# Tiles that end with their expert's last row, zero rows ahead of each region, and a first tile at the third position

### What does this kernel compute?

```python
x = x + xattn(ctx, ctx, layernorm(x), ssm_kernel, D, 8)
# xattn: kv = k_i * v_j per head, y = causal convolution of kv along the sequence + kv * D,
#        out_j = sum over i of y_ij * q_i
x = x + ffn(layernorm(x), router_w, Wa, Wb)
# ffn: softmax of the router's logits, the two largest, rw divided by their sum
for e in range(8):
    out = out + combine[:, e, None] * (x @ Wa[e] @ Wb[e])
```

### What was edited?

Each expert's region now begins with one block of 128 zero rows, and the rows behind it. An expert's tiles are laid so that the last one ends with its last row; the first one may reach back into the zero rows. The places of the zero blocks are therefore known when the program is built: 16 in front of the regions and 7 spare ones. They are written two per slot from slot 2 to slot 13, where before the 7 spare ones were written in slot 2 and eight for each group, at places read from the table, in the slot before the group opens (18 and 30). The table has no list of ends any more; a group's opening waits for the table as such. Its steps are changed so that tiles start from `offset`, the end less 128 times the number of tiles, and finding the outputs takes three steps and not five. A group's first tile comes at the third position of the slot in which it opens (in slot 19) and not at the first; as tiles keep their order, each later one moves by one A position.

```diff
-TAB, YTAB = 13, 18
+TAB, YTAB = 13, 16
+ZERO_BLOCKS = [base + e * (n + 1) for base, n in zip(WBASE, WINDOWS) for e in range(E)] + list(range(SPARE, SPARE + E - 1))
...
-                fresh = t if t < NT and opens(window_of_tile(t)) <= s else None
+                fresh = t if t < NT and (opens(window_of_tile(t)), 2) <= (s, p) else None
...
-            def clear_rows(win, e):
-
-                if e == 0:
-                    sp.wait_ge(s_tab, YTAB * win + TAB)
-                    ends[win] = loaded(mybir.EngineType.SP, table[0:1, win % 2, 0:E], ROWS - P)
-                sp.dma_start(sorted_x[bass.ds(ends[win][e], P), :].rearrange("p (n c) -> p n c", n=NB), no_row).then_inc(s_zero, 16)
+            def clear_rows(block):
+                if block == 0:
+                    sp.wait_ge(s_set, 2)
+                at_row = ZERO_BLOCKS[block] * P
+                sp.dma_start(sorted_x[at_row:at_row + P, :].rearrange("p (n c) -> p n c", n=NB), no_row).then_inc(s_zero, 16)
...
-                sp.wait_ge(s_zero, 16 * (E - 1 + E * (win + 1)))
+                sp.wait_ge(s_zero, 16 * len(ZERO_BLOCKS))
+                sp.wait_ge(s_tab, YTAB * win + TAB)
...
-                if s == 2:
-                    sp.wait_ge(s_set, 2)
-                    for k in range(E - 1):
-                        sp.dma_start(sorted_x[(SPARE + k) * P:(SPARE + k + 1) * P, :].rearrange("p (n c) -> p n c", n=NB), no_row).then_inc(s_zero, 16)
+                for block in range(2 * (s - 2), 2 * (s - 2) + 2):
+                    if 0 <= block < len(ZERO_BLOCKS):
+                        clear_rows(block)
...
-                    for win in range(NW):
-                        if s == opens(win) - 1 and p < E // 2:
-                            clear_rows(win, 2 * p)
-                            clear_rows(win, 2 * p + 1)
...
-                if k == 0:
-                    ins = nc.vector.tensor_copy(out[:, 0:E], ends[0:1])
...
+                    ins = nc.vector.scalar_tensor_tensor(offset, upto_e, -float(P), ends_sb[:], ALU.mult, ALU.add)
                 elif k == 5:
-                    ins = nc.vector.scalar_tensor_tensor(jump[0:1], count[0:1], -float(P), cst[0:1, K_JUMP + win * E:K_JUMP + (win + 1) * E], ALU.mult, ALU.add)
+                    ins = nc.vector.tensor_tensor(jump[0:1], offset[0:1, 1:E + 1], offset[0:1, 0:E], ALU.subtract)
...
-        regions = WBASE[i] + np.arange(E) * (n + 1)
+        regions = WBASE[i] + np.arange(E) * (n + 1) + 1
```

More of the change, by code:

```diff
@@ L75 @@
 K_TRIL = K_THR + E * sum(WINDOWS)
-K_JUMP = K_TRIL + E * E
-K_BASE = K_JUMP + NW * E
-K_K = K_BASE + NW * E
+K_K = K_TRIL + (E + 1) * E
 K_ROW = K_K + MAXT
@@ L288, in build @@
         scaled, ex = sb("scaled", [P, 2, QUAD]), sb("ex", [P, 2, QUAD])
-        full = sb("full", [P, E * max(E, max(WINDOWS))])
-        of_e, ends_sb = sb("of_e", [P, 4, E]), sb("ends_sb", [P, E])
-        upto = full[:, 0:E * E]
+        full = sb("full", [P, E * max(E + 1, max(WINDOWS))])
+        of_e, ends_sb = sb("of_e", [P, 4, E + 1]), sb("ends_sb", [P, E + 1])
+        upto = full[:, 0:(E + 1) * E]
         passed = sb("passed", [P, MAXT * E])
         of_k = sb("of_k", [P, 2, MAXT])
-        table = sb("table", [1, 2, E + 2 * MAXT], I32)
+        table = sb("table", [1, 2, 2 * MAXT], I32)
         xg = sb("xg", [P, TR, L])
@@ L368, in chunk_of @@
         def chunk_of(kind, win, k, n):
-            lo = E + kind * MAXT + k
+            lo = kind * MAXT + k
             return table[0:1, win % 2, lo:lo + n]
@@ L373, in _ @@
         def _(sp):
-            rows, ends = {}, {}
+            rows = {}
             no_row = zeros[:].unsqueeze(1).to_broadcast([P, NB, P])
@@ L557, in _ @@
             nc.gpsimd.memset(rstd1[:, 0:1], 1.0).then_inc(s_set, 1)
-            pool.wait_ge(s_set, 3)
+            nc.gpsimd.memset(ends_sb[:, E:E + 1], float(SPARE * P)).then_inc(s_set, 1)
+            pool.wait_ge(s_set, 4)
             power(shift1[:, 0:1], rstd1[:, 0:1], s_set)
-            pool.wait_ge(s_set, 4)
+            pool.wait_ge(s_set, 5)
             scale1(0, 1, 1)
@@ L1286, in keep_ends @@
                     dve.wait_ge(s_tab, YTAB * win)
-                nc.vector.tensor_copy(ends_sb[:], m_ps[:, 64:64 + E]).then_inc(s_tab, 1)
+                nc.vector.tensor_copy(ends_sb[:, 0:E], m_ps[:, 64:64 + E]).then_inc(s_tab, 1)
             def make_table(win, k):
@@ L1292, in make_table @@
                 thr = K_THR + E * FIRST[win]
-                ends = ends_sb[:]
+                ends = ends_sb[:, 0:E]
                 out = table[0:1, win % 2]
-                count, upto_e, jump = (of_e[:, i] for i in range(3))
+                count, upto_e, offset, jump = of_e[:, 0, 0:E], of_e[:, 1], of_e[:, 2], of_e[:, 3, 0:E]
                 some = full[:, 0:E * n].rearrange("o (e j) -> o e j", j=n)
@@ L1300, in make_table @@
                 if k == 0:
-                    ins = nc.vector.tensor_copy(out[:, 0:E], ends[0:1])
-                elif k == 1:
                     ins = nc.vector.tensor_tensor(some, ends.unsqueeze(2).to_broadcast([P, E, n]),
                                                   cst[:, thr:thr + E * n].rearrange("o (e j) -> o e j", j=n), ALU.is_gt)
+                elif k == 1:
+                    ins = nc.vector.tensor_reduce(count, some, AX_X, ALU.add)
                 elif k == 2:
-                    ins = nc.vector.tensor_reduce(count, some, AX_X, ALU.add)
+                    ins = nc.vector.tensor_tensor(upto.rearrange("o (a b) -> o a b", b=E), count.unsqueeze(1).to_broadcast([P, E + 1, E]),
+                                                  cst[:, K_TRIL:K_TRIL + (E + 1) * E].rearrange("o (a b) -> o a b", b=E), ALU.mult)
                 elif k == 3:
-                    ins = nc.vector.tensor_tensor(upto.rearrange("o (a b) -> o a b", b=E), count.unsqueeze(1).to_broadcast([P, E, E]),
-                                                  cst[:, K_TRIL:K_TRIL + E * E].rearrange("o (a b) -> o a b", b=E), ALU.mult)
+                    ins = nc.vector.tensor_reduce(upto_e, upto.rearrange("o (a b) -> o a b", b=E), AX_X, ALU.add)
                 elif k == 4:
-                    ins = nc.vector.tensor_reduce(upto_e, upto.rearrange("o (a b) -> o a b", b=E), AX_X, ALU.add)
+                    if win == 0:
+                        dve.wait_ge(s_set, 4)
+                    ins = nc.vector.scalar_tensor_tensor(offset, upto_e, -float(P), ends_sb[:], ALU.mult, ALU.add)
                 elif k == 5:
-                    ins = nc.vector.scalar_tensor_tensor(jump[0:1], count[0:1], -float(P), cst[0:1, K_JUMP + win * E:K_JUMP + (win + 1) * E], ALU.mult, ALU.add)
+                    ins = nc.vector.tensor_tensor(jump[0:1], offset[0:1, 1:E + 1], offset[0:1, 0:E], ALU.subtract)
                 elif k == 6:
-                    ins = nc.vector.tensor_tensor(over, ks.unsqueeze(2).to_broadcast([1, tiles, E]), upto_e[0:1].unsqueeze(1).to_broadcast([1, tiles, E]), ALU.is_ge)
+                    ins = nc.vector.tensor_tensor(over, ks.unsqueeze(2).to_broadcast([1, tiles, E]), upto_e[0:1, 0:E].unsqueeze(1).to_broadcast([1, tiles, E]), ALU.is_ge)
                 elif k == 7:
@@ L1322, in make_table @@
                 elif k == 10:
-                    ins = nc.vector.scalar_tensor_tensor(out[:, E:E + tiles], of_k[0:1, 1, 0:tiles], float(WBASE[win] * P),
-                                                         cst[0:1, K_ROW:K_ROW + tiles], ALU.add, ALU.add)
+                    ins = nc.vector.scalar_tensor_tensor(out[:, 0:tiles], of_k[0:1, 1, 0:tiles], offset[0:1, 0:1], cst[0:1, K_ROW:K_ROW + tiles],
+                                                         ALU.add, ALU.add)
                 else:
-                    ins = nc.vector.tensor_scalar(out[:, E + MAXT:E + MAXT + tiles], of_k[0:1, 0, 0:tiles], float(E - 1), float(L), ALU.min, ALU.mult)
+                    ins = nc.vector.tensor_scalar(out[:, MAXT:MAXT + tiles], of_k[0:1, 0, 0:tiles], float(E - 1), float(L), ALU.min, ALU.mult)
                 ins.then_inc(s_tab, 1)
             def find_outputs(win, k):
-                n = WINDOWS[win]
-                count, upto_e, moved = of_e[:, 0], of_e[:, 1], of_e[:, 3]
+                n, offset = WINDOWS[win], of_e[:, 2, 0:E]
                 chosen = passed[:, 0:2 * n * E].rearrange("p (k i e) -> p k i e", k=2, e=E)
@@ L1337, in find_outputs @@
                 if k == 0:
-                    ins = nc.vector.tensor_tensor(moved, upto_e, count, ALU.subtract)
+                    ins = nc.vector.tensor_tensor(chosen, masks[:, :, 0:n, :], offset.unsqueeze(1).unsqueeze(1).to_broadcast([P, 2, n, E]), ALU.mult)
                 elif k == 1:
[L1340 to L1343, removed]
                     ins = nc.vector.tensor_reduce(back, chosen, AX_X, ALU.add)
@@ L1346, in find_outputs @@
                     dve.wait_ge(s_slot, last_head(win) // QUAD + 1)
-                    ins = nc.vector.tensor_tensor(out_of[:, :, hs], back, slot_of[:, :, hs], ALU.add)
```

(7 more changed lines are left out.)

### What does the profiler show before the change?

How to read it: one execution, slowest core, us unless ns; L and a number is a source line. 1 busy time by engine, 2 the same in 40 slices (tenths; PEclk the granted TensorE clock), 3 DMA queues, 4 the chain that set the end, 5 groups by cost and what they waited for, 6 DMA issues and landing times.

```text
span 674.0 us, 11007 instructions
## 1 busy us (share of the span) xinstructions
PE 633.1 (94%) x3260; PEld 481.7 (71%) x3260; DVE 498.3 (74%) x1079; ACT 336.5 (50%) x877; POOL 199.7 (30%) x188
## 2 busy tenths in 40 slices
PE   4999998998999998699999999999999899999994
PEld 3787786876778776587888787787877666765441
DVE  3899998998999999588788887778884343700147
ACT  4565455554554545356557555545444755653000
POOL 1002164065146228200611034101600477000760
PEclk9999999999999999799999999999999999999998
DMA  7465567347326337644665447444683699875683
GB/s 245 144 181 159 153 184 240 125 140 269 113 88 221 126 115 223 210 132 139 218 188 153 140 140 250 132 121 140 223 246 110 201 367 368 284 265 227 196 279 141
DMA packets 85688, 127.98 MB, mean 190 GB/s; under 512 B 8000, under 2 KB 40384, under 8 KB 85632
## 3 DMA queue, kind: packets, MB, share of 16 engines
q1 hardware_dynamic: 76672, 97.92, 46.0%
q0 software_dynamic: 8960, 29.37, 12.2%
HBM read 79.73 MB, written 47.53 MB: 189 GB/s over the span
## 4 chain that ended last, share of the span: by engine, by line
PE 66%; DVE 16%; DMA 7%; issue 6%; SPq 3%; ACT 0%; DVEq 0%; ACTq 0%
PE y L805 23%; PE h_ps L874 9%; PE o_ps L894 8%; PE xg_ps L855 4%; PE y L946 4%; PE y L919 4%; DVE weighted L1130 4%; DMA weighted<-in_x_turned_dram 3%; PE m_ps L829 3%; DMA xg<-sorted_rows 3%; DVE weighted L1125 2%; DVE weighted L1113 2%; PE xg_ps L805 2%; PE t_ps L779 2%; PE o_ps L805 2%
## 5 line engine op out<-in xcount | busy, mean ns | idle before, releaser
L805 PE MATMUL y<-pair,toep 128*128 128x256 f32 (+1 forms) x904 | 240.2, 407 | 0.5 <-DMA toep<-padded_taps 0.5
L805 PEld LDWEIGHTS y<-pair,toep 128*128 128x128 f32 x904 | 165.1, 193 | 34.9 <-DMA toep<-padded_taps 0.9
L511 POOL TENSOR_TENSOR rstd<-ve,minus_half 128x2 f32<-128x2 f32 (+2 forms) x26 | 26.9, 1035 | 299.8 <-DVE ve L1042 299.7
L874 PEld LDWEIGHTS h_ps<-wa,xg_turned 128*128 128x128 f32 x560 | 71.6, 193 | 30.3 <-issue 28.6
L536 POOL DMA_INDIRECT sorted_rows<-xn,slot_of x56 | 75.5, 1348 | 26.3 <-issue 14.9
L654 ACT COPY xg_turned<-xg_ps 128x512 f32<-128x512 f32 x70 | 41.2, 588 | 73.0 <-PE xg_ps L855 72.3
L874 PE MATMUL h_ps<-wa,xg_turned 128*128 x560 | 76.8, 281 | 0.3 <-ACT xg_turned L654 0.2
L1113 DVE TENSOR_TENSOR weighted<-y,qs 128x320 f32<-128x320 f32 x78 | 38.3, 491 | 49.7 <-PE y L805 49.3
L894 PE MATMUL o_ps<-wb,hidden_turned 128*128 x140 | 72.8, 601 | 0.8 <-ACT hidden_turned L666 0.8
L1130 DVE TENSOR_TENSOR weighted<-weighted 128x768 f32<-128x768 f32 x64 | 61.3, 957 | 10.0 <-issue 6.0
L1125 DVE TENSOR_TENSOR weighted<-weighted 128x768 f32<-128x768 f32 x64 | 61.3, 957 | 1.5 <-ACT weighted L592 1.1
(11 more groups left out here) (146 smaller groups left out, 1036.9 us busy)
## 6 DMA issues: line engine op xcount, KB each, us to landing
xg<-sorted_rows SPq DMA_DIRECT2D x70, 256.0 KB, 3.6
outputs<-yo SPq DMA_DIRECT2D x70, 256.0 KB, 3.3
c_in<-in_c_t_dram SPq DMA_DIRECT2D x32, 352.0 KB, 4.8
x<-in_x_t_dram SPq DMA_DIRECT2D x32, 256.0 KB, 5.1
toep<-padded_taps SPq DMA_DIRECT2D x32, 256.0 KB, 4.3
weighted<-in_x_turned_dram SPq DMA_DIRECT2D x32, 256.0 KB, 3.3
out_dram<-x SPq DMA_DIRECT2D x32, 256.0 KB, 2.8
sorted_rows<-zeros SPq DMA_DIRECT2D x23, 256.0 KB, 4.1
```

Of the source, the lines that this page charges most:

```text
L511: nc.gpsimd.tensor_tensor(out, base, minus_half[:, 0:n], ALU.pow).then_inc(done, 1)
L805: product = pe.matmul(unit_ps[bank_of(no)][:, 0:hi - lo], toep[:, h % 2, (r - n) * P:(r - n + 1) * P], pair[:, h % 2, n, lo:hi], start=(n ...
L874: product = pe.matmul(h_ps[:, 0:RANK], xgt[:, n * P:(n + 1) * P], wa_flat[:, bass.ds(offsets[t] + n * RANK, RANK)], start=(n == 0), stop=( ...
```

### How long did it take before?

| | before |
|---|---|
| median of 3 runs | 674.99 us |
| the profiled execution | 675.76 us, span 674.0 us |
| TensorE matmuls busy | 633.1 us (94%) |
| VectorE busy | 498.3 us (74%) |
| ScalarE busy | 336.5 us (50%) |
| GpSimd busy | 199.7 us (30%) |
| mean granted TensorE clock | 0.991 of full speed |
| DMA | 127.98 MB, mean 190 GB/s |
| writes of zero rows | 23, 256 KB each, 4.1 us median from issue to landing |
| loads of turned x | 32, 256 KB each, 3.3 us median |
| chain that ended last | PE 66%, VectorE 16%, DMA 7%, issue 6%, SyncE's queue 3% |

### What happened to the run time?

Faster: a run takes 0.83% less time than it did.

The kernel after takes 668.6 us (median of 8 runs, 665.44 to 670.75) against 674.5 us of the kernel before in the same comparison (8 runs, 673.17 to 675.51): a ratio of 0.9917, 95% interval 0.9893 to 0.9941. It is 5.9 us faster. In a second comparison, on the chip that ran the first four experiments, the same kernel had 668.97 us against 673.18 us, 0.9929 (0.9906 to 0.9952).

What follows compares the result with a forecast made beforehand. Bounds: TensorE's 5.3 us stall at the first group's opening, and slot 2's zero writes ahead of the turned x. Sum: 675.0 - 5.3 - 3 + 4 = 670.7, said as 670.2 us for fewer table steps; range 665.5 to 674.0 us.

Steps and rivals of the forecast that it cites:

- The stall of 5.3 us goes in whole: Opening of the first group, slot 19: TensorE's whole wait before its first tile should go, 5.3 us.
- the opening of the second group: Where the second group opens: TensorE has no stall there to give back.
- The rows are asked for at about 267 us: SyncE's queue before the first tile: rows requested at about 267 us, landing near 270 us after a 2.73 us fetch.
- Two parts for one stall: First group's opening: zero writes leave the chain and TensorE asks two positions later; together they remove 5.3 us, counted once.
- The tile moved out of slot 19 gives nothing: The tile leaving slot 19 is done after the convolutions, where TensorE is full: no cost and no gain.
- Two zero writes in slot 2 in place of seven give 3 us: Slot 2: the load of the turned x starts behind fewer zero writes, freeing some 3 us.
- Early writes cost 4 us: Slots 3 to 13: about 1 us in each of three slots with scattered rows, 1 us for the others.
- The two steps less in the table give half a microsecond: Table on VectorE: two small steps fewer per group, taking the forecast from 670.7 to 670.2 us.
- The way to 680 us: Early zero writes delay the turned x in nearly all eleven slots by some 1.2 us, 13 in all; slower: chance 0.10.

Runs made afterwards that it cites:

- the first four experiments: Kernel before with only tile order changed, 669.78 us; kernel after with first position, 671.37, with zero writes in quiet slots, 666.81, and unchanged, 668.97.

### Why was the prediction right?

The prediction was 670.2 us, 4.3 us of the 674.5 faster; measured were 668.6 us. The main cause of the gain is the opening of the first expert group in slot 19: TensorE had stood still 5.33 us there for rows whose fetch was queued behind eight zero writes, and then worked for about 4 us at the lower clock. Without the zero writes in that chain the stretch around it is 7.16 us shorter (38.66 us before, 31.50 us with the writes moved early and the tile order unchanged, the same tiles in both). With the writes moved to slots in which no rows are scattered and the tile order unchanged, the whole kernel took 666.99 us against 674.5.

Below, a slot's interval runs from its four transposes of the attention's result to those of the next slot, on TensorE.

- **The stall of 5.3 us goes in whole: right.** The wait for the first tile's rows was 0 in the trace of the kernel after, and also with the zero writes moved and the tile left at the first position. As forecast, the opening of the second group gave nothing: TensorE waits for the rows of its first tile in neither profile, and the intervals of slots 28 to 31 agree within 0.01 us.
- **The rows are asked for at about 267 us, once SyncE has passed the slot's other work: too early.** That is 1.1 us behind the transposes of slot 18. In the kernel after the request came 3.72 us behind them, since SyncE then waits 2.0 us for the group's scattered rows to land. It was soon enough even for the first position: there the rows landed about 0.9 us before TensorE came to them.
- **A term was missing: the low clock behind the stall.** The sum took the stall at its own length. The granted clock was 0.50 from 278 to past 282 us, the work after the stall ran slower, and 1.83 us more went with the stall (7.16 less 5.33). The rows for it stood in the trace before, in the first tile's hidden layer at 2.07 us beside the next at 1.14.
- **Two parts for one stall: half seen.** The prediction counted the stall once, but named both parts, the zero writes moved early and the later first tile, as its cure. The writes alone took away all of it. With the later position alone the profile shows 2.04 us of stall and 3.42 us of slower work left (5.46 of the 7.16), in the longest of eight executions; the median fell by 3.4 us (669.78 against 673.18 us, ratio 0.9946, interval 0.9929 to 0.9963). With the zero writes out of the way of the scattered rows, the medians of third and first position were 1.2 us apart (665.81 and 666.99 us), within the noise. 0.81 us of that is a wait at the last tile that the prediction didn't foresee: with the first position the last output follows directly on the turning of its hidden rows.
- **The tile moved out of slot 19 gives nothing: nearly right.** It takes 2.34 us there, and the work after the convolutions grows by nearly as much: without the waits for rows (2.04 us before, 0.19 us after) and for the last tile (0.81 us before), that part took 145.3 us before and 147.1 us after, 1.8 us more.
- **Two zero writes in slot 2 in place of seven give 3 us: the right place, twice the size.** They gave 1.58 us. The chain showed the transfer of the turned x on it for 4.36 us, up to 53.03 us, but VectorE was busy for most of that; its idle time before the step that needed the turned x was 1.49 us.
- **Early writes cost 4 us: the size about right, the places partly wrong.** They cost 1.95 and 1.72 us, in slots 6 and 10, where the scattered rows are sent. The third such slot, 14, cost 0.10 us, since the writes end in slot 13. The other slots cost nothing in this profile; in those of the other kernels with early writes slot 8 took up to 0.60 us longer. With no zero writes in slots 6 and 10, 1.30 and 1.48 us came back there in one profile (slot 6 took 14.34 to 15.73 us in three profiles, with the writes 17.03 to 17.14), and 2.2 us of the time (666.81 against 668.97 us, intervals that overlap).
- **The two steps less in the table give half a microsecond: wrong.** The interval in which VectorE makes the table and takes the steps behind it took 14.10 us before and 14.15 after; so nothing of them reached TensorE.
- **The way to 680 us**, by which the early writes delay the turned x in nearly all of the eleven slots, failed: two slots lost 1.7 us or more, and no other of them more than 0.60.

The sum by what was measured, with the opening, slot 2, the wait at the last tile and slots 6 and 10: 674.5 - 7.16 - 1.58 - 0.81 + 1.95 + 1.72 = 668.6 us. That it meets the median so closely is partly luck: runs of the kernel after differ by 5 us, and the two profiled executions are 8.6 us apart (spans of 674.0 and 665.4 us) and not 5.9. Left out here are the waits of the last tiles for their rows (1.85 us less in the profile after; between 0 and 2.1 us in the eight profiles), the moved tile (0.5 us) and the start up to slot 1 (0.45 us).

What stays open: with the zero writes early in slots 2 to 13 and the tile order unchanged, the time was 671.37 us, only 1.8 us below the kernel before on the same chip and 2.4 us above the kernel after. Its trace up to slot 20 shows no loss at the opening, and its excess lies behind the convolutions: from the transposes of slot 32 to the end it took 147.9 us, the kernel after 147.2, though it had a tile of about 2 us less to do there. 0.81 us of this is the wait at the last tile and 0.4 us waits for tiles' rows; for the rest, the granted clock was 0.83 in the first 10 us of that part, where the profiles of the kernels before and after show 1.00. The kernel with the same tile order and the writes in quiet slots shows such a fall at the same place, 0.66, and none of the five profiles with the later position does. Whether the later position keeps the clock up there, and what that is worth in other executions, was not tested.

### What carries over to other kernels?

Work that fills a place known only at run time can often be made independent of the counts by choosing the other end of the layout; it then moves off the chain between the count and the first load, and here that alone removed the stall. Before moving such transfers earlier, look for the slots in which the DMA engines are already busy (here where rows are scattered) and leave them out: the same writes cost 3.7 us in two of twelve slots, and in the others nothing in one profile and at most 0.6 us in a slot in the rest. When a stall of TensorE is priced, compare the same instructions behind it and later, and add what the low clock costs; when a load that comes late is priced, take the consumer's idle time, not the transfer's length (here 1.49 us of idling, 4.36 us of transfer on the chain, and 1.58 us won).

### What did the runs show of the hardware?

A shorter stall was followed by more slow work, in one profile of each kernel. Behind 5.33 us of idling the stretch lost 1.83 us to slower work; behind 2.04 us of idling, with only the tile order changed, it lost 3.42 us, with a granted clock of 0.74 in the 10 us around the stall and 0.92 in the next 10. Of two executions of the kernel after, with the same two gaps in slot 18 (1.69 and 1.10 us in one, 1.68 and 1.10 us in the other) and no stall at the tile, the first went on at the full clock and the second had 0.83 over the next 10 us, which cost 1.4 us. What decides when the clock falls after such short gaps was not isolated.

With the DMA engines busy 0.97 of the time, SyncE needed 2.52 us to issue one 256 KB load that took it 0.56 us in the same slot of the kernel before, where they were busy 0.77. So a transfer into busy engines cost time at the issuing end too, and SyncE's next issue started only behind it, at 100.42 us. The Trainium skill, "DMA: Bandwidth & Descriptors", section "Queues, rings and completion order", says that each DMA engine consumes the descriptors of a ring in order. This fits a load that waits behind the two zero writes issued ahead of it on the same queue; no run here shows the order within one engine.
